# LoRA products of gate and up over two sequences each, with B gathered in two parts

## The diff under test

- A LoRA product of gate or up covers two sequences (64 of the subtile's 128 rows) and has on its 128 contraction rows two copies of the high and the low part of B for these two sequences. The high part of t stands on one pair of copies and the low part on the other, so one product replaces the two of high and low t. There are 8 products a chunk as before, of 64 columns.
- t is masked, summed and spread so that a transposition gives this layout; VectorE has one more addition per tile, and the last step writes high or low by partition.
- B's table is stored in two parts, chunks 0 to 4 and chunks 5 to 10. Each part has one set of four gathered tiles (two subtiles, two pairs), used by every tile in turn. GpSimd issues 8 gathers of B per tile, before 2.
- GpSimd gathers the next tile's first part, then takes x's maximum, then copies down A; before it copied down A ahead of x's maximum.
- In tile 0 the bank `x_ps` is lent to the first block for one chunk (before: three), and the first block's second output and some scale steps are moved.

```diff
+B_CHUNKS = [5, FC - 5]
+B_WIDTH = [n * P for n in B_CHUNKS]
+PPS = BPS // 2
...
-        X_LENT = (at[FIRST_WITH], at[FIRST_WITH + 3])
+        X_LENT = (at[FIRST_WITH], at[FIRST_WITH + 1])
+        TAIL_AFTER = at[FIRST_WITH + 1] + 2
...
-        SCALE_DN_AB_WITH, SCALE_DN_W_WITH = 4, 8
+        SCALE_DN_AB_WITH, SCALE_DN_W_WITH = 3, 8
...
-                    for t in range(2):
-                        sp.dma_start(b_up_tab[t * AR + h * P:t * AR + (h + 1) * P, g * FP:(g + 1) * FP],
-                                     bg_out[:, h, t, g * FP:(g + 1) * FP]).then_inc(s_up_out, 16)
+                    for k in range(2):
+                        store_b_up(k, g, h)
...
-            def gather_b_gu(t):
+            def gather_b_gu(t, k):
                 pool.wait_ge(idx_ready, t.n + 1)
-                if not isinstance(t.n, int) or t.n > 0:
-                    pool.wait_ge(gu_psum, FC * (t.n - 1))
+                if t.n > 0:
+                    pool.wait_ge(gu_psum, FC * (t.n - 1) + (B_CHUNKS[0] if k == 0 else FC))
                 for s in range(SPT):
-                    gather(b_gu[t.par][s][:, :], b_up_tab, t, s, 1, bg_loaded[t.par])
+                    for q in range(PPS):
+                        gather(b_gu[k][s][q][:, :, :].rearrange("p g n -> p (g n)"), b_up_tab[k], t, s, 2 + q, bg_loaded[k])
...
+                    gather_b_gu(t, 1)
                     if has_next:
                         masked_weights(t.next())
-                        gather_b_gu(t.next())
                         gather_a_gu(t.next())
                     gather_bd(t)
+                    readied = READIED_FIRST + 2 * t.n - 1
+                    if has_next:
+                        ready_all_reduce(readied)
+                        gather_b_gu(t.next(), 0)
+                        all_x_max(t.next())
                     gather_ad(t)
-                    ready_all_reduce(READIED_FIRST + t.n)
-                    if has_next:
-                        all_x_max(t.next())
+                    ready_all_reduce(readied + (1 if has_next else 0))
                     all_act_max(t)
...
+                nc.vector.tensor_tensor(t_sum[:, :, :, :], t_parts[:, :, 0, :, :], t_parts[:, :, 1, :, :], ALU.add
+                                        ).then_inc(tsum_ready, 1)
+                dve.wait_ge(tsum_ready, t.n + 1)
                 for s in range(SPT):
-                    nc.vector.tensor_tensor(tm[:, s, :, :, :], bc(t_parts[:, s, 0, :, :], 2, 2), bc(t_parts[:, s, 1, :, :], 2, 2),
+                    pairs = [t_sum[:, s, :, q * 2 * RANK:(q + 1) * 2 * RANK] for q in range(PPS)]
+                    nc.vector.tensor_tensor(tm[:, s, :, :, :], bc(pairs[0], 2, 4), bc(pairs[1], 2, 4),
                                             ALU.add).then_inc(tm_ready, 1)
...
-                nc.vector.tensor_tensor(at[1], tT_ps, at[0], ALU.subtract).then_inc(tlo_ready, 1)
+                nc.vector.scalar_tensor_tensor(tT[t.par][:, :, :, :], t_high[:, :, :, :], t_is_low[:, 0:1], tT_ps, ALU.mult, ALU.add
+                                               ).then_inc(tlo_ready, 1)
...
                 for g in range(2):
                     for s in range(SPT):
-                        for j in range(2):
-                            mm = nc.tensor.matmul(bank[:, g, s * P:(s + 1) * P], b_gu[t.par][s][:, columns(g)],
-                                                  tT[t.par][:, j, g, s * P:(s + 1) * P], start=False, stop=g + s + j == 3)
+                        for q in range(PPS):
+                            tok = slice(q * 2 * ROWS, (q + 1) * 2 * ROWS)
+                            mm = nc.tensor.matmul(bank[:, g, s * P:(s + 1) * P][:, tok], b_gu[k][s][q][:, g, at:at + P],
+                                                  tT[t.par][:, s, g, tok], start=False, stop=g + s + q == 3)
```

More of the change, by code:

```diff
@@ L105, in sem @@
             return ctx.enter_context(nc.semaphore(name))
-        b_up_tab = nc.dram_tensor("b_up_tab", (2 * AR, 2 * FP), F16).ap()
+        b_up_tab = [nc.dram_tensor(f"b_up_tab_{k}", (2 * AR, 2 * w), F16).ap() for k, w in enumerate(B_WIDTH)]
         b_dn_tab = nc.dram_tensor("b_dn_tab", (2 * AR, H), F16).ap()
@@ L127, in cond_resid_kernel @@
         col_tab = sb("col_tab", [P, SUBS, C_N], F32)
-        idx_tab = sb("idx_tab", [P, SUBS, 2], I32)
+        idx_tab = sb("idx_tab", [P, SUBS, 2 + PPS], I32)
+        t_is_low = sb("t_is_low", [P, 1], F32)
         x1 = [sb(f"x1_{p}", [P, SPT, H], F32) for p in range(2)]
         cols = [sb(f"cols_{p}", [P, SPT, C_N], F32) for p in range(2)]
-        idx = [sb(f"idx_{p}", [P, SPT, 2], I32) for p in range(2)]
+        idx = [sb(f"idx_{p}", [P, SPT, 2 + PPS], I32) for p in range(2)]
         w_sess_g = [[sb(f"w_sess_g_{p}{s}", [P, HID], F32) for s in range(SPT)] for p in range(2)]
@@ L169, in cond_resid_kernel @@
         b_sess2 = sb("b_sess2", [N_SESS, 2 * HID], F32, prep)
-        part_i = sb("part_i", [P, 4], I32, prep)
-        part_f = sb("part_f", [P, 4], F32, prep)
-        spread = sb("spread", [P, 5, SUBS], F32, prep)
+        part_i = sb("part_i", [P, 5], I32, prep)
+        part_f = sb("part_f", [P, 5], F32, prep)
+        pair_sel = ob_buf[0:BPS, 0:PPS * P].rearrange("b (q n) -> b q n", q=PPS)
+        spread = ob_buf[:, PPS * P:PPS * P + (5 + PPS) * SUBS].rearrange("p (k q) -> p k q", q=SUBS)
         cmask = sb("cmask", [P, SUBS], F32, prep)
-        idx_f = sb("idx_f", [P, SUBS, 2], F32, prep)
-        sb("gap", [P, 88], F32, prep)
+        idx_f = sb("idx_f", [P, SUBS, 2 + PPS], F32, prep)
+        sb("gap", [P, 182], F32, prep)
         bg_out = sb("bg_out", [P, HALF_AR, 2, 2 * FP], F16, prep)
@@ L178, in cond_resid_kernel @@
         iota_i = g_buf[:, 1, :].bitcast(I32)
+        pair_sel_i = g_buf[0:BPS, 0, P:(1 + PPS) * P].bitcast(I32).rearrange("b (q n) -> b q n", q=PPS)
         in_w_gu = w_gu[:, :, :, :].rearrange("p c t f -> p (c t f)").bitcast(F32)
@@ L198, in cond_resid_kernel @@
         prep.close()
+        b_gu = [None, [[sb(f"b_gu_1{s}{q}", [P, 2, B_WIDTH[1]], F16) for q in range(PPS)] for s in range(SPT)]]
         act_t = sb("act_t", [P, 2, FC, TOK], F16)
-        b_gu = [None, [sb(f"b_gu_1{s}", [P, 2 * FP], F16) for s in range(SPT)]]
         o_tile = [sb(f"o_tile_{s}", [P, H], F32) for s in range(SPT)]
@@ L213, in cond_resid_kernel @@
         g_more_late = sb("g_more_late", [P, 2, H], F32)
-        sb("rest_of_w_down", [P, 2304], F32)
-        tm = sb("tm", [P, SPT, 2, 2, BPS * RANK], F32)
+        sb("rest_of_w_down", [P, 2048], F32)
+        tm = sb("tm", [P, SPT, 2, BPS, PPS * RANK], F32)
+        t_sum = sb("t_sum", [P, SPT, 2, BPS * RANK], F32)
         th = sb("th", [P, 2, TOK], F32)
@@ L220, in cond_resid_kernel @@
         act = sb("act", [P, FC, TOK], F32)
-        b_gu[0] = [sb(f"b_gu_0{s}", [P, 2 * FP], F16) for s in range(SPT)]
+        b_gu[0] = [[sb(f"b_gu_0{s}{q}", [P, 2, B_WIDTH[0]], F16) for q in range(PPS)] for s in range(SPT)]
         xT = [sb(f"xT_{p}", [P, 2, HC, TOK], F16) for p in range(2)]
@@ L232, in cond_resid_kernel @@
         t_parts = sb("t_parts", [P, SPT, 2, 2, BPS * RANK], F32)
-        tT = [sb(f"tT_{p}", [P, 2, 2, TOK], F16) for p in range(2)]
+        t_high = sb("t_high", [P, SPT, 2, P], F16)
+        tT = [sb(f"tT_{p}", [P, SPT, 2, P], F16) for p in range(2)]
         junk = [xT[1][:, :, :, :].rearrange("p t c n -> p (t c n)").bitcast(BF16),
@@ L273, in cond_resid_kernel @@
         ws_loaded = [sem(f"w_sess_gathered_{p}") for p in range(2)]
-        bg_loaded = [sem(f"b_gu_gathered_{p}") for p in range(2)]
+        bg_loaded = [sem(f"b_gu_gathered_{k}") for k in range(2)]
         bd_loaded = sem("b_dn_gathered")
@@ L285, in cond_resid_kernel @@
         tmask_ready, tdmask_ready = sem("t_parts_masked"), sem("td_parts_masked")
+        tsum_ready = sem("t_parts_summed")
         gelu_ready, ob_ready = sem("gelu_ready"), sem("first_out_ready")
@@ L296, in cond_resid_kernel @@
         tdm_ready, tdlo_ready, out_ready = sem("td_masked"), sem("td_lo_ready"), sem("out_ready")
-        CONSTS_SPREAD = 17
+        CONSTS_SPREAD = 19
         K_A, K_B, K_W, K_T = 0, 1, 2, 3
@@ L417, in transpose_x, with store_b_up @@
                                        x_split(t, s)).then_inc(xT_loaded, 16)
+            def store_b_up(k, g, h):
+                at, w = g * FP + k * B_WIDTH[0], B_WIDTH[k]
+                table = b_up_tab[k].rearrange("(t h p) n -> p h t n", t=2, p=P)
+                sp.dma_start(table[:, h, :, g * w:(g + 1) * w], bg_out[:, h, :, at:at + w]).then_inc(s_up_out, 16)
             def load_w(st, w, name):
@@ L507, in _ @@
                            base=0, channel_multiplier=-1).then_inc(s_iota, 1)
+            for q in range(PPS):
+                nc.gpsimd.iota(pair_sel_i[:, q, :].rearrange("b (d k n) -> b d k n", d=4, n=RANK), [[0, 4], [1, 2], [0, RANK]],
+                               base=2 * q, channel_multiplier=-1).then_inc(s_iota, 1)
```

(71 more changed lines are left out.)

## What the kernel has to compute

```python
def _L0(x, session_ids, channel_counts, seq_lens, W_sess, b_sess, W2, b2):
    h = gelu(einsum('bct,bch->bht', x * cmask, W_sess[session_ids]) + b_sess[session_ids])
    return (einsum('bht,hs->bst', h, W2) + b2) * tmask

def _L1(x, W_gate, W_up, W_down, A_gate, B_gate, A_up, B_up, A_down, B_down, lora_indices):
    # H = 512, F = 1376, 16 adapters of rank 16, SCALE = 0.5
    def lora_add(base, inp, A, B):
        t = einsum('bri,bni->bnr', A[lora_indices], inp)
        return base + einsum('bor,bnr->bno', B[lora_indices], t) * SCALE
    gate = lora_add(einsum('bnh,fh->bnf', x, W_gate), x, A_gate, B_gate)
    up = lora_add(einsum('bnh,fh->bnf', x, W_up), x, A_up, B_up)
    act = silu(gate) * up
    return lora_add(einsum('bnf,hf->bnh', act, W_down), act, A_down, B_down)

x = x + _L0(x, ...)
x = x + _L1(x, ...)
```

## Where the time went without the edit

| | |
|---|---|
| Time, median of 3 runs | 999.39 us (998.72 to 1001.07) |
| Profiled execution, its own time | 1000.37 us |
| Span of the profile | 998.6 us |
| TensorE matmul busy | 944.5 us (95%) |
| TensorE weight load busy | 712.6 us (71%) |
| VectorE busy | 545.0 us (55%) |
| ScalarE busy | 288.4 us (29%) |
| GpSimd busy | 246.1 us (25%) |
| DMA | 72.58 MB, mean 73 GB/s |

### Its profile

The page is one execution under the profiler, slowest core; times in us unless marked ns, Lnnn a source line. Parts: engine busy times, 40 slices in busy tenths (PEclk is TensorE's granted clock), DMA queues, the critical chain, the costliest instruction groups (busy, mean ns, idle before and its releaser), DMA issues.

```text
span 998.6 us, 21735 instructions
## 1 busy us (share of the span) xinstructions
PE 944.5 (95%) x8600; PEld 712.6 (71%) x8600; DVE 545.0 (55%) x1227; ACT 288.4 (29%) x513; POOL 246.1 (25%) x480
## 2 busy tenths in 40 slices
PE   2787789999999999999999999999999999999998
PEld 2555675868777696868777686868687786868684
DVE  5876674645546273646546372746465463736343
ACT  3754452323223131323222231213232231312211
POOL 1220025132231414032321414040323214140110
PEclk9999899999999999999999999999999999999999
DMA  9850323121031313021111313031211213131000
GB/s 215 320 169 1 135 80 119 29 78 48 18 108 25 112 23 114 22 83 54 56 60 26 111 25 113 22 114 23 82 54 34 83 25 112 25 111 23 28 7 22
DMA packets 61984, 72.58 MB, mean 73 GB/s; under 512 B 39729, under 2 KB 43002, under 8 KB 61882
## 3 DMA queue, kind: packets, MB, share of 16 engines
q1 hardware_dynamic: 54186, 42.86, 14.7%
q0 software_dynamic: 7168, 28.32, 8.6%
q10 hardware_dynamic: 528, 0.00, 0.0%
HBM read 50.98 MB, written 11.80 MB: 63 GB/s over the span
## 4 chain that ended last, share of the span: by engine, by line
PE 85%; DVE 6%; ACT 3%; issue 3%; DMA 3%; SPq 1%; POOL 0%; ACTq 0%; DVEq 0%; POOLq 0%
PE gu_ps L1315 42%; PE d_ps L1337 23%; PE gu_ps L1327 7%; PE o_ps L1371 2%; DMA xT<-x_split_late 2%; PE h_ps L1270 2%; PE h_ps L1260 2%; PE d_ps L1342 1%; PE h_ps L1286 1%; DVE sq_own L931 1%; PE o_ps L1372 1%; PE d_ps L1243 1%; DMA b_gu<-b_up_tab,idx 1%; PE h_ps L1296 1%; PE h_ps L1287 1%
## 5 line engine op out<-in xcount | busy, mean ns | idle before, releaser
L1315 PE MATMUL gu_ps<-xT,w_gu 128*128 128x256 f16 x4224 | 495.1, 274 | 0.5 <-DVE w_gu L983 0.5
L1315 PEld LDWEIGHTS gu_ps<-xT,w_gu 128*128 128x128 f16 x4224 | 408.4, 98 | 77.0 <-issue 22.3
L1337 PE MATMUL d_ps<-dn,act_t 128*128 128x512 f16 x1056 | 240.1, 381 | 2.0 <-DVE dn L983 2.0
L764 ACT ACTIVATE th<-gu_ps,u_gu 128x256 f32<-128x256 f32 x176 | 81.1, 469 | 433.8 <-PE gu_ps L1327 433.7
L1337 PEld LDWEIGHTS d_ps<-dn,act_t 128*128 128x128 f16 x1056 | 101.9, 98 | 117.6 <-ACT dn L689 2.2
L1064 DVE SCALAR_TENSOR_TENSOR silu<-th,gu_ps 128x256 f32<-128x256 f32 x176 | 73.4, 417 | 187.0 <-ACT th L764 185.0
L1327 PE MATMUL gu_ps<-tT,b_gu 128*128 128x128 f16 x1408 | 107.4, 219 | 2.1 <-DMA b_gu<-b_up_tab,idx 2.1
L1327 PEld LDWEIGHTS gu_ps<-tT,b_gu 128*128 128x128 f16 x1408 | 93.3, 98 | 6.3 <-issue 2.3
L1067 DVE SCALAR_TENSOR_TENSOR act<-gu_ps,u_gu,silu 128x256 f32<-128x256 f32 x176 | 85.2, 484 | 6.2
L1105 DVE SCALAR_TENSOR_TENSOR o_tile<-d_ps,a_exp,x 128x512 f32<-128x512 f32 x32 | 24.0, 750 | 102.3 <-PE d_ps L1342 102.3
L1054 DVE TENSOR_REDUCE a_max<-act 128x1 f32<-128x256 f32 x176 | 73.1, 415 | 3.3
(11 more groups left out here) (196 smaller groups left out, 921.5 us busy)
## 6 DMA issues: line engine op xcount, KB each, us to landing
x<-in_x SPq DMA_DIRECT2D x32, 256.0 KB, 4.3
out<-o_tile SPq DMA_DIRECT2D x32, 256.0 KB, 2.6
b_up_tab<-bg_out SPq DMA_DIRECT2D x8, 352.0 KB, 3.0
wgu_st<-in_L_cond_W_down SPq DMA_DIRECT2D x2, 1376.0 KB, 7.1
wgu_st<-in_L_cond_W_gate SPq DMA_DIRECT2D x1, 2560.0 KB, 11.9
wgu_st<-in_L_cond_W_up SPq DMA_DIRECT2D x1, 2560.0 KB, 11.3
dn<-in_L_cond_A_down SPq DMA_DIRECT2D x1, 1376.0 KB, 6.4
w_gu<-in_L_cond_B_gate SPq DMA_DIRECT2D x2, 640.0 KB
```

The lines of the kernel that those rows point to most:

```text
L764: nc.scalar.activation(th[:, (t.par + c) % 2, :], gu_ps[(t.par + c) % 2][:, 0, :], ACT.Tanh, scale=u_gu[t.par][:, 0:1].bitcast(F32)).then_ ...
L1315: nc.tensor.matmul(bank[:, g, :], w_gu[:, h, i, columns(g)], xT[t.par][:, j, h, :], start=g + h + k == 0, stop=False)
L1337: nc.tensor.matmul(d_ps[s][:, :], act_t[:, i, c, s * P:(s + 1) * P], w_dn[:, c, j, :], start=first and k == 0, stop=False)
```

## Expected

TensorE was taken to bound the steady tiles. From 999.4 us, 36 won by narrower LoRA products and 2 lost at the start gave 965 us, range 957 to 980.

## Timing with the edit

The kernel now needs 3.0% less time.

The kernel after takes 969.38 us (968.47 to 970.95), the kernel before beside it 999.49 us: a ratio of 0.9698, interval 0.9681 to 0.9716, 30 us less. The profiled execution has a span of 966.7 us, 31.9 less than before.

The account below looks back on a forecast made before the run.

Parts of the forecast that it names:

- The price of a narrow product: LoRA products of gate and up: 0.028 us per 64-column product, a chunk from 0.45 to 0.23 us, 36 us over 165 chunks.
- The rival: LoRA products: weight loads of 0.042 us set the pace; a chunk saves 0.11 us, 18 us in all, time 983 us.
- Tile 0: First tile, waiting on preparation, not bound by TensorE: 11 chunks give next to nothing; lent bank may give 1 us back.
- The first step: In tile 0, not bound by TensorE, narrower LoRA products in its 11 chunks give next to nothing.
- The mis-sized term: In tile 0, the changed loan of the PSUM bank `x_ps` may give 1 us back.
- The start: Before the first LoRA product: two more gathers lengthen the wait ending at 65.76 us by about 2 us; constants add 0.5.
- The steady tiles: After tile 0: TensorE sets the time, busy 60.00 of 60.00 us; GpSimd has room, VectorE's extra sum stands beside idle time.
- The strongest way to the other side: Gathers ahead of x's maximum make x late; TensorE idles over 2.4 us in 15 tiles, 1003 us; slower given 0.03.

## Looking back

### Why the prediction was right in its total, and wrong in two of its terms

**The main cause.** The kernel became 30 us faster mostly because a LoRA product of gate or up covers 64 columns and no longer 128. With all else of the change in place and only the products widened again to 128 columns, the kernel took 995.11 us beside 1000.69 of the kernel before, so without the narrow products only 5.6 us of the gain are left. The second cause is tile 0's new order, worth about 9 us: put alone into the kernel before it gave 991.76 us. Against both stand 14.2 us of new waits of TensorE for VectorE.

**The price of a narrow product: right.** The step was that a LoRA product of 64 columns takes 0.028 us: a chunk (128 of the feed-forward columns) was to fall from 0.45 to 0.23 us, and the 165 chunks after tile 0 to give 36 us. It was read from a pair of products of the down side, one of 128 and one of 64 columns, said to take 0.083 us; it takes 0.085 (22 pairs in 1.87 us), which changes nothing. The chain after has 0.23 us for eight. The rival, that a weight load of at most 0.042 us sets the pace of such products, fell: eight times 0.042 would be 0.34. For this the Trainium skill (TensorE: Matmul & The Clock Gate, section "Back-to-back issue gap") states a sustained spacing of about 81 ns for 128 columns, set by product and weight load together; the traces here have 56 ns for 128 and 28 for 64, and the measurement decides.

**Tile 0: wrong.** The steps were that its 11 chunks give next to nothing, that the two extra gathers cost 2 us, the constants 0.5, and that the shorter loan of the PSUM bank `x_ps` gives 1 us back. In truth its down projection started 9.35 us earlier (141.68 for 151.03). The first step held: with the products of 128 columns again that start was 142.28, only 0.60 us later. The mis-sized term is the loan and the order that goes with it: put alone into the kernel before they brought the start from 151.03 to 142.98, 8 us. In the kernel before, TensorE's transposes of weights waited for VectorE to split the groups before them in the same banks, 12.2 us in all; one part of that wait, 8.6 us, stood in the prediction, and was taken as a reason why tile 0 would give nothing, when a third bank relieves just that. With the new order alone the wait was 5.2 us; with the old order put back into the kernel after it rose from 4.1 to 13.1 us. These runs move the loan, the first block's output and the scale steps together, so the share of each is not shown. A part of the gain was TensorE's clock: in the kernel before, after a wait of 4.3 us, the granted clock was 0.83 between 100 and 120 us, a mean of its two levels, and 24 main products took 5.01 us; in the kernel after it was 1.00 there, the full 2.4 GHz, and 24 products took 2.62. Another 1.8 us are one instruction of VectorE's, the scaling of a mask, which took 2.03 us beside GpSimd's copies of down A in the kernel before and 0.25 us ahead of them in the kernel after.

**The start: near in its size, wrong in its cause.** The first LoRA product came 1.94 us later (67.70 for 65.76), where 2 us for two more gathers and 0.5 for constants had been forecast. But the whole shift was already there when VectorE began to search the weights' maxima (17.72 for 15.78), behind the extra index tables, constants and small products. The four gathers cost nothing on top: the last one is issued later, but it lands 5.51 us after its issue, where the last of the two large ones took 8.02.

**The steady tiles: wrong.** The prediction took TensorE as the only bound and put nothing down for VectorE and GpSimd, VectorE being half busy and GpSimd having room in a period of 57 us (the chain has 55.15 for a tile, 497.29 to 552.44). That average hides a stretch of some 9 us per tile in which VectorE's only pause is 0.85 us, for ScalarE's half of the split: the next tile's first block, its split, and three chunks' products. In the kernel before there was no slack left at its end: VectorE's product ended at 471.44 us, and TensorE's next chunk began at 471.50, 0.17 us later than a chunk that does not wait. Now TensorE waits there once in each of 14 tiles, 14.2 us in all. Two causes add up, and each was measured apart:

- TensorE's faster pace, 0.64 us a tile, 9.3 us in all: three chunks of 0.22 us less for TensorE to reach the bank that VectorE is to free. With products of 128 columns again the wait fell from 14.2 to 4.9 us.
- GpSimd's copies of down A, 0.35 us a tile, 4.9 us in all. The change moved them behind x's maximum, and there they run beside VectorE's split of x, which takes 922 ns (median) and not 748. With the copies held back until the split was done it took 748 ns, the wait of a steady tile fell from 0.99 to 0.64 us, and a steady tile from 53.81 to 53.46 us. The time was 968.28 us beside 972.16, a difference within the spread of the kernel after (966.74 to 973.46), so it is not shown in the time. The Trainium skill (SBUF — State Buffer, section "Who interferes with whom") states that a VectorE instruction with two SBUF inputs contends with a GpSimd instruction that reads SBUF. By that rule the split, which reads x and its high part from SBUF, contends with copies that read down A from SBUF; the trace agrees, with 922 against 748 ns.

**The strongest way to the other side: half right.** It was that the gathers ahead of x's maximum make x late, over 2.4 us in each of 15 tiles. In the steady tiles GpSimd sits idle for 2.05 us before x's maximum, and the gathers cost nothing. In tile 1, where GpSimd comes late out of tile 0, it did happen: x's maximum was held up by the four gathers, and TensorE waited 1.3 us in one execution and 4.7 in another.

**The sum.** Forecast were 36 us won and 2 lost, 965 us; measured were 36 + 9 won and 14 lost, 969. Two errors of opposite sign, 11 us in tile 0 and 14 in the steady tiles, left 3 to 4. With the first alone the sum would have been 954 us, below the range of 957 to 980; with the second alone 979, just inside it. That the time came so close to 965 is luck.

### What to carry to other kernels

When the bound engine is made faster, look for the stretch in which a half-idle engine works almost without a pause: the slack there, here none, and not the share of busy time, says how much of the gain is kept. A wait for buffers that the profile shows in the startup is a first size for what one more buffer can give, so size that term by the wait itself (here 12.2 us, of which 7.0 went). And ask of work that moves on GpSimd which VectorE instruction it will then run beside.

### What the runs showed of the hardware

- A stream of 64-column products, each with its own 128x128 float16 weight load, runs at 0.23 us for eight, 28 ns each; the weight loads stay hidden.
- VectorE's split of 128x512 took 748 ns alone and 922 to 924 ns (median) beside GpSimd's copies. A copy took 480 ns (median) and 1013 at most in the kernel after, 495 at most before, and 753 at most with the copies held back until the split was done: both sides pay.
- Ahead of the first all-reduce of a tile GpSimd sat idle for about 6 us with nothing shown as the cause (88.8 us for 15 in the kernel before, 90.4 in the kernel after). With the copies of down A put ahead of it the idle time came behind them, at full length (6.04 us), so x's maximum was taken late, and the kernel took 982.86 us. The Trainium skill (GPSIMD Engine Reference, section "Instruction dispatch") states about 6 us for the first call into freshly loaded code, with no visible instruction. By that statement the idle time would be such a load, and the trace agrees in the length.
- The kernel after spread over 6.7 us (966.74 to 973.46). Two of its profiles, of 966.7 and 971.7 us, differ by 3.4 us in tile 1's wait. After that wait the slower one had a granted clock of 0.50 for 6 us (24 products took 5.30 us for 2.79), and it had 0.74 in the first 60 us where the other had 1.00. Why GpSimd comes to tile 1 later in one than in the other stays open.
